# An attention block of 16 images on one core: a projection's products split five and seven, with an operand's placement, a Newton iteration, gating and bias additions at other units

## The chip, the cores and the metric

One core of a Trainium2 chip runs the whole program. The metric is the device time of one execution in microseconds (us). The engines are TensorE (PE, with its weight loads shown as PEld), VectorE (DVE), ScalarE (ACT), GpSimd (POOL) and SyncE (SP), which issues the transfers.

## The reference

For each of 16 images of 1024 tokens and 512 channels: a group norm over 32 groups of 16 channels, SiLU, a projection to queries, keys and values of 8 heads of 64, softmax attention within each head, an output projection with a bias, and the input added back.

```python
xn = jax.nn.silu(group_norm(x, gn_scale, gn_offset))
q, k, v = jnp.split(jnp.einsum('bxyc,cd->bxyd', xn, w_qkv), 3, axis=-1)
sim = jnp.einsum('bhdi,bhdj->bhij', q * HEAD_CH ** -0.5, k)      # per head
out = jnp.einsum('bhij,bhdj->bhid', jax.nn.softmax(sim, axis=-1), v)
return jnp.einsum('bxyd,dc->bxyc', out, w_out) + b_out + x
```

## The kernel before

Every operand of a product is held as two f16 halves, a high and a low part; a product of two such operands over 512 channels is twelve matmuls (4 blocks of channels, 3 combinations of parts).

An image is 4 **steps**, one for each pair of heads, and a step is 16 **units**: `(s, u)` is unit u of step s, and an image has 64 of them. Each engine has its own instruction list, written out by hand in the same unit order, and semaphores tie the lists together. What the units hold:

- PE: every unit computes 4 matmuls of **scores** into one of two slots of `ST` (`scores`, L1318 and L1319) and multiplies the probabilities of the unit two before by V (`times_v`, 18 small matmuls into `PV`, L1348). Two units, an even one and the odd one after it, share one **side job** (`side`, L1203): one projection of twelve matmuls into the bank `SD`, for queries or keys ("qk"), values ("v") or the output ("out"). `part=0` runs in the even (first) unit, `part=1` in the odd (second) one. The even unit also has the **maxima** (`top_use`, L1218): four matmuls on half the rows into `TP` and the other slot of `ST`, from which the softmax's shift is taken. Eight units of an image have transposes as well: `x_in` to channel-major at (0,1), (0,5), (0,7), (0,9) (L1276), and the attention output at (0,3), (2,3), (2,11), (3,7) (L1283).
- ACT: two exponentials a unit (`P32` in f32, L740, and `Ph` in f16, L743), the high half of a side job in the odd unit (QK L697, V L702), the copies out of transposes, and the SiLU's `z` and `th` (L724, L731).
- DVE: the low half of the probabilities for keys of the first half (L976), the side job's low half (L864, L869, L876), both maxima reductions (L919, L926), the sums of `PV` (`sums`, L984 to L986), SiLU's gating (L962), the output's low half (L897).
- POOL: the low half of the probabilities for the second half (L620), normalising (L630), the next image's group statistics with Newton steps for the inverse root (`newton`, L568 to L575, then `coefficients`, L581 to L592), the SiLU result's halves (`high_xn` L603, `low_xn` L597), and the bias on the residual (`add_bias`, L608).
- SP: all transfers, in one list: loads of `x_in` (`load_x`, L415: each waits until the transposes before it have read the one buffer), residual loads (L421), stores (L437), `place` (L448 and L451: six transfers inside SBUF that put the next pair's queries and keys where the scores read them), the rows of shifts (L457, L461) and one copy of V (L468).

The waits on which the order turns: an odd unit's scores wait for the exponentials of the even unit before (the slot is the same); an even unit's maxima wait for the exponentials of the odd unit before; after a unit with transposes of the output, the maxima wait for the DVE's L897, and stand behind the first part of the side job. `exponentials` of unit v wait for the POOL's L620 of unit v-2. `silu_z` and `silu_tanh` of block i wait for `low_xn` of block i-2. SP runs its list strictly in order.

Images are counted from 0. Statistics, SiLU and the first projections in an image belong to the next image, so they run in images 0 to 14, 15 times; the output projection in steps 0 and 1 belongs to the image before.

Tables of unit numbers (L157 to L164) say where statistics, Newton steps, `z`, `th`, gating and bias additions stand. The loop is over two images; the program starts with steps 0 and 1 of the first and ends with the rest of the last two.

Of the kernel before, what the change touches and what calls it, by code (L numbers as in the profile page):

```python
# [30 lines left out]
RSQRT_GUESS = float(0x5F3759DF)  # L31
NEWTON = 3
PIECES = 2 * CC
NORMED_MAX = float(GROUP * TOK) ** 0.5
Q_SCALE, K_SCALE, V_SCALE = 3, 4, 5
Q_HI, Q_LO, K_HI, K_LO = (0, 1), 2, (3, 4), 5
# [76 lines left out]
def unit_part(step, u, last=False):  # L113


    return [("part", u % TB, u // TB)] if last and step == 3 else []
# [39 lines left out]

BN_AT = {(0, 7): (0, 2), (0, 9): (4, 6), (0, 11): (1, 3), (0, 12): (5,), (0, 13): (7,)}  # L157
DEVIATION_AT = (1, 2)
AGGREGATE_AT, NEWTON_AT = (0, 14), (1, 5)
Z_AT = [(1, 8), (1, 10), (1, 12), (1, 14), (2, 2), (2, 4), (2, 8), (2, 10)]  # L160
TANH_AT = [(1, 9), (1, 11), (1, 12), (2, 0), (2, 2), (2, 6), (2, 8), (2, 10)]
GATE_AT = [(1, 11), (1, 13), (1, 15), (2, 1), (2, 3), (2, 7), (2, 9), (2, 11)]
BIAS_AT = {(3, 4): 0, (3, 6): 1, (3, 10): 2, (3, 12): 3}
LATE_BIAS_AT = {(1, 0): 4, (1, 4): 5, (1, 8): 6, (1, 10): 7}  # L164


def halves_at(step, u):
# [69 lines left out]
def conv_attention(nc, x, gamma, beta, w_qkv, w_out, b_out, out):  # L237
# [4 lines left out]
    with ctx:  # L242
# [154 lines left out]
        def _(sp):  # L397
# [72 lines left out]
            def step(b, s, cnt, first=False, last=False):  # L470
                for u in range(16):
                    for use in unit_part(s, u, last):
                        cnt.passed(use)
                    if u % 2 == 0:
                        for use in unit_job(s, u, first, last):
                            cnt.passed(use)
                    if s == 0 and not last:
                        if u in (1, 5, 7):
                            load_x(b + 1, (1, 5, 7).index(u) + 1)
                    if s == 0 and u == 12:  # L480
                        move_v(b)
                    if s == 1 and u == 0 and not first:
                        load_res(b - 1, 7)
                    if s == 2 and u == 4:
                        for t in range(0 if last else 4):
                            load_res(b, t)
                    if last and s in (1, 2) and u == 2:
                        load_end(s - 1)
                    if u == 5 and not (last and s == 3):
                        place((s + 1) % 4, cnt)  # L490
                    if s == 3 and u == 14 and not isinstance(b, int):
                        load_x(b + 2, 0)
                    for pair, qb in unit_shift(s, u, last):
                        if qb == 7:
                            place_shift(b, pair, 1)
                    for pair, qb in unit_shift(s, u - 2, last):
                        if qb == 3:
                            place_shift(b, pair, 0)
                    if u % 2 == 1:
                        for use in unit_job(s, u, first, last):  # L500
                            if use[0] == "out":
                                store(b - 1, use[1], cnt.side)
                                if 1 <= use[1] <= 3:
                                    load_res(b - 1, use[1] + 3)
# [10 lines left out]
            with nc.Fori(0, B // 2 - 1, engines=[sp.engine], hint_back_edge=True) as two:  # L515
                b, now = two * 2, cnt.later(two * 2)
# [22 lines left out]
        def _(pool):  # L539
# [20 lines left out]
                pool.wait_ge(dev_step, 2 * image + 2)  # L560
                nc.gpsimd.tensor_tensor(vd, dev2, mv[:, :, 1], ALU.add).then_inc(dev_ready, 1)

            def newton(image):

                n = 4 * NEWTON * (image - 1)
                pool.wait_ge(guess_ready, image + 1)
                for i in range(0, 4 * NEWTON, 4):
                    nc.gpsimd.tensor_tensor(nt[:, 0, :], root, root, ALU.mult).then_inc(newton_step, 1)  # L568
                    pool.wait_ge(newton_step, n + i + 1)
                    nc.gpsimd.tensor_tensor(nt[:, 1, :], nt[:, 0, :], half_v, ALU.mult).then_inc(newton_step, 1)  # L570
                    pool.wait_ge(newton_step, n + i + 2)
                    nc.gpsimd.tensor_tensor(nt[:, 0, :], three_halves, nt[:, 1, :], ALU.subtract
                                            ).then_inc(newton_step, 1)
                    pool.wait_ge(newton_step, n + i + 3)
                    nc.gpsimd.tensor_tensor(root, root, nt[:, 0, :], ALU.mult).then_inc(newton_step, 1)  # L575
                    pool.wait_ge(newton_step, n + i + 4)
# [17 lines left out]
            def low_xn(image, par, i):  # L594
                c, half = i % CC, i // CC
                pool.wait_ge(xn_hi, PIECES * image + i + 1)
                nc.gpsimd.tensor_tensor(xn[:, par, c, half, 1], z[:, i % 2], xn[:, par, c, half, 0],  # L597
                                        ALU.subtract).then_inc(xn_lo, 1)

            def high_xn(image, par, i):  # L600
                c, half = i % CC, i // CC
                pool.wait_ge(xn_f32, PIECES * image + i + 1)
                nc.gpsimd.tensor_tensor(xn[:, par, c, half, 0], z[:, i % 2], ones[:].to_broadcast([P, HALF]), ALU.mult  # L603
# [31 lines left out]
            def step(b, s, par, first=False, last=False):  # L635
                for u in range(16):
                    v = 16 * s + u
                    if not (first and v == 0):
                        low_probs(b, v - 1)
                    if v % 4 == 3 and not (first and v == 3):  # L640
                        normalise(b, v // 4 - 1)
                    if (s, u) == DEVIATION_AT and not last:
                        deviations(b + 1, TOPS_TO_MEAN + Count.PER_IMAGE["top"] * b)
                    if (s, u) == NEWTON_AT and not last:
                        newton(b + 1)
                        coefficients(b + 1)
                    high, low = halves_at(s, u)
                    if (low and not last) or ((s, u) in BIAS_AT and not last) or ((s, u) in LATE_BIAS_AT and not first):
                        pool.wait_ge(lo_dve, UNITS * b + v)
                    if not last:  # L650
                        for i in high:
                            high_xn(b + 1, 1 - par, i)
                        for i in low:
                            low_xn(b + 1, 1 - par, i)
                    if (s, u) in BIAS_AT and not last:
                        add_bias(b, BIAS_AT[s, u])
                    if last and s == 2 and u >= TB:
                        add_bias_end(u - TB)
                    if (s, u) in LATE_BIAS_AT and not first:
                        add_bias(b - 1, LATE_BIAS_AT[s, u])  # L660

            deviations(0, 1)
            for i in range(PIECES):
                low_xn(0, 0, i)
# [3 lines left out]
            with nc.Fori(0, B // 2 - 1, engines=[pool.engine], hint_back_edge=True) as two:  # L668
                b = two * 2
# [17 lines left out]
        def _(act):  # L687
# [31 lines left out]
            def silu_z(image, par, i):  # L719
                c, tokens = i % CC, bass.ts(i // CC, HALF)  # L720
                act.wait_ge(coef_ready, image + 1)

                wait(act, xn_lo, PIECES * image + i - 1)
                nc.scalar.activation(z[:, i % 2], X[:, par, c, tokens], ACT.Identity, scale=az[:, c:c + 1],  # L724
                                     bias=bz[:, c:c + 1])

            def silu_tanh(image, par, i):
                c, tokens = i % CC, bass.ts(i // CC, HALF)

                wait(act, xn_lo, PIECES * image + i - 1)  # L730
                nc.scalar.activation(th[:, i % 2], X[:, par, c, tokens], ACT.Tanh, scale=ah[:, c:c + 1],  # L731
# [21 lines left out]
            def step(b, s, par, cnt, first=False, last=False):  # L753
                for u in range(16):
# [12 lines left out]
                    for use in turns if output_turned(s, u + 1) else []:  # L767
                        turned(use, image_of(use, b, s), 1 - par, cnt)
                    if (s, u) in Z_AT and not last:
                        silu_z(b + 1, 1 - par, Z_AT.index((s, u)))  # L770
                    if (s, u) in TANH_AT and not last:
                        silu_tanh(b + 1, 1 - par, TANH_AT.index((s, u)))
                    for use in unit_max(s, u, last) + unit_stats(s, u, last):
# [14 lines left out]

            for n, use in enumerate([None] * PIECES + JOBS_PROLOGUE):
                if use is None:  # L790
# [42 lines left out]
        def _(dve):  # L833
# [167 lines left out]
            def step(b, s, par, cnt, first=False, last=False):  # L1001
# [38 lines left out]
                for use in unit_job(s, 15, first, last):  # L1040
# [12 lines left out]
                                                op0=ALU.mult, op1=ALU.max))  # L1053
            then(nc.vector.scalar_tensor_tensor(out=bound[:], in0=absg[:], scalar=NORMED_MAX, in1=absb[:],
                                                op0=ALU.mult, op1=ALU.add))
# [139 lines left out]
        def _(pe):  # L1195
            PASSES = [(c, i, j) for c in range(CC) for i, j in ((0, 0), (0, 1), (1, 0))]

            def three_passes(bank, stationary, moving, part, pieces=None):

                for c, i, j in PASSES if part is None else PASSES[:6] if part == 0 else PASSES[6:]:  # L1200
                    if pieces is not None and i + j == 0:
                        pe.wait_ge(xn_lo, pieces + c + 1)
                    ins = nc.tensor.matmul(bank, stationary(i, c), moving(j, c),  # L1203
                                           start=(c == 0 and i + j == 0), stop=(c == CC - 1 and i == 1))
                return ins
# [233 lines left out]
            with nc.Fori(0, B // 2 - 1, engines=[pe.engine], hint_back_edge=True) as two:  # L1439
                b, now = two * 2, cnt.later(two * 2)  # L1440
# [48 lines left out]
```

## Time and profile before

| | |
|---|---|
| median of 3 runs | 3549.29 us (3547.53 to 3552.13) |
| the profiled execution, its own time | 3555.4 us |
| its span, first to last instruction | 3553.7 us |
| PE busy | 3437.8 us, 97% of the span |
| DVE, ACT, POOL busy | 82%, 76%, 58% |
| mean granted TensorE clock | 0.994 |
| DMA, share of 16 engines | 25.9% on SP's queue |

The chain that ended last lies on PE for 61% of the span, on "issue" for 13%, POOL 9%, DVE 5%, ACT 4%, DMA 4%, SP 3%. Busy shares are a mean over the span, and a matmul's end in the profile is modelled: one of 512 columns shows 0.38 us, while the next starts 0.216 us after it. So PE's waits are read from the starts of its instructions.

### The profile page before, as it was taken

The numbers are of one execution on the slowest core, as the hardware profiler recorded it, in microseconds if no ns is written. First come the engines' busy times: TensorE is split into PE (matmuls) and PEld (weight loads), VectorE is DVE, ScalarE is ACT, GpSimd is POOL, SyncE is SP. The second block draws the span as 40 slices with busy tenths as digits, with TensorE's granted clock in tenths as the row PEclk, the third lists the DMA queues.
The fourth block names the chain that finished last, engine by engine and source line by source line (L and its number), as shares of the span: only waits on it lengthen the run. The fifth ranks groups of instructions, "written<-read, shape, count | busy, mean of one in ns | idle before, by whom it ended". The sixth has DMA issues, their size and how long they took to land.

```text
span 3553.7 us, 90056 instructions
## 1 busy us (share of the span) xinstructions
PE 3437.8 (97%) x31822; PEld 1894.5 (53%) x31822; DVE 2910.8 (82%) x3949; ACT 2710.1 (76%) x2883; POOL 2068.3 (58%) x1998
## 2 busy tenths in 40 slices
PE   5899999999999999999999999999999999999998
PEld 2455555555555555555555555555555555555554
DVE  8787878878788787887878878787887878888777
ACT  3687877878778787787877878787787877878776
POOL 1464655647556474664747556475564756646556
PEclk8999999999999999999999999999999999999999
DMA  2213313232132222323122131321322213232231
GB/s 99 71 37 78 88 31 103 54 87 65 37 101 54 83 66 53 84 57 96 51 74 82 42 101 43 96 71 37 101 53 83 66 45 92 53 93 57 51 93 40
DMA packets 180060, 245.79 MB, mean 69 GB/s; under 512 B 51488, under 2 KB 84256, under 8 KB 179616
## 3 DMA queue, kind: packets, MB, share of 16 engines
q1 hardware_dynamic: 179616, 239.94, 25.9%
q8 instruction: 271, 4.44, 0.6%
q14 instruction: 173, 1.42, 0.1%
HBM read 88.35 MB, written 33.82 MB: 34 GB/s over the span
## 4 chain that ended last, share of the span: by engine, by line
PE 61%; issue 13%; POOL 9%; DVE 5%; ACT 4%; DMA 4%; SPq 3%; POOLq 0%; DVEq 0%; ACTq 0%
PE SD L1203 24%; PE PV L1348 13%; PE ST L1318 8%; PE ST L1319 8%; PE TP L1218 5%; POOL Pl L620 5%; DMA x_in<-in_x 2%; SPq L448 2%; PE ST L1276 1%; PE ST L1283 1%; ACT Ph L743 1%; ACT P L740 1%; SPq L451 1%; DVE Pl L976 1%; POOL O L630 1%
## 5 line engine op out<-in xcount | busy, mean ns | idle before, releaser
L620 POOL TENSOR_TENSOR Pl<-P,Ph 128x512 f16<-128x512 f32 x1024 | 1334.8, 1304 | 1175.7 <-ACT Ph L743 1169.5
L740 ACT ACTIVATE P<-ST,cns 128x1024 f32<-128x1024 f32 x1024 | 1140.8, 1114 | 733.2 <-PE ST L1319 680.5
L743 ACT ACTIVATE Ph<-ST,cns 128x1024 f16<-128x1024 f32 x1024 | 1133.9, 1107 | 0.0
L976 DVE TENSOR_TENSOR Pl<-P,Ph 128x512 f16<-128x512 f32 x1024 | 864.5, 844 | 74.5 <-ACT Ph L743 69.7
L1348 PEld LDWEIGHTS PV<-V,Ph 128*128 128x128 f16 x10240 | 760.6, 97 | 264.0 <-issue 118.1
L1348 PE MATMUL PV<-V,Ph 128*128 128x129 f16 (+2 forms) x10240 | 864.0, 210 | 10.1 <-DVE pv_sum L986 3.8
L1348 PE MATMUL PV<-V,Pl 128*128 128x65 f16 x8192 | 832.6, 192 | 3.0 <-issue 3.0
L1318 PE MATMUL ST<-QK 128*128 128x512 f16 x2048 | 776.6, 379 | 15.8 <-ACT Ph L743 9.7
L1319 PE MATMUL ST<-QK 128*128 128x512 f16 x2048 | 776.3, 379 | 0.0
L1348 PEld LDWEIGHTS PV<-V,Pl 128*128 128x128 f16 x8192 | 721.8, 98 | 65.0 <-issue 0.5
L1203 PE MATMUL SD<-X,wq 128*128 128x512 f16 x3036 | 740.9, 380 | 14.6 <-DVE wq L1092 9.2
L926 DVE TENSOR_REDUCE mx<-ST 128x1 f32<-128x1024 f32 x512 | 623.4, 1218 | 22.4 <-PE ST L1218 20.9
L919 DVE TENSOR_REDUCE mx<-TP 128x1 f32<-128x1024 f32 x512 | 620.4, 1212 | 0.0
L1203 PEld LDWEIGHTS SD<-X,wq 128*128 128x128 f16 x3036 | 278.5, 98 | 337.5 <-issue 26.8
L1203 PE MATMUL SD<-wq,X 128*128 128x512 f16 x1488 | 362.6, 380 | 5.6 <-DVE wq L1092 3.3
L1203 PE MATMUL SD<-wo,OT 128*128 128x512 f16 x1440 | 352.0, 381 | 0.0
L1218 PE MATMUL TP<-QK 64*128 64x512 f16 x1024 | 316.8, 389 | 22.1 <-ACT Ph L743 13.3
L1318 PEld LDWEIGHTS ST<-QK 128*128 128x128 f16 x2048 | 201.4, 98 | 220.6 <-ACT Ph L743 39.9
L1218 PE MATMUL ST<-QK 64*128 64x512 f16 x1024 | 317.4, 390 | 0.0
L864 DVE SCALAR_TENSOR_TENSOR QK<-SD,sc,QK 128x512 f16<-128x512 f32 x253 | 189.6, 749 | 143.1 <-ACT QK L697 119.3
L1319 PEld LDWEIGHTS ST<-QK 128*128 128x128 f16 x2048 | 199.6, 97 | 171.3 <-issue 0.3
L630 POOL TENSOR_TENSOR O<-pv_sum,den 128x256 f32<-128x256 f32 x256 | 240.1, 938 | 1.5 <-DVE pv_sum L986 1.5
(135 smaller groups left out, 2763.3 us busy)
## 6 DMA issues: line engine op xcount, KB each, us to landing
QK<-QK SPq DMA_DIRECT2D x384, 256.0 KB, 4.7
x_in<-in_x SPq DMA_DIRECT2D x61, 512.0 KB, 3.8
res<-in_x SPq DMA_DIRECT2D x120, 256.0 KB, 3.7
out<-res SPq DMA_DIRECT2D x120, 256.0 KB, 3.0
V<-V SPq DMA_DIRECT2D x16, 1040.0 KB, 6.5
QK<-shift_rows SPq DMA_DIRECT2D x256, 64.0 KB, 2.9
V<-in_L_conv_w_qkv SPq DMA_DIRECT2D x4, 768.0 KB, 10.4
shift_rows<-ms SPq DMA_DIRECT2D x128, 2.0 KB, 3.2
```

The source lines that it names most:

```text
L620: nc.gpsimd.tensor_tensor(Pl[:, v % 4, HALF:], P32[:, v % 2, HALF:], Ph[:, v % 4, HALF:], ALU.subtract).then_inc(lo_pool, 1)
L630: nc.gpsimd.tensor_tensor(O32[:, pair % 2, 4 * q:4 * q + 4, rows_of(hh)], pv_sum[:, half % 2], den[:, half % 2, :].unsqueeze(2).to_broadca ...
L740: nc.scalar.activation(P32[:, v % 2, :], ST[:, slot, :], ACT.Exp, scale=cns[:, 0:1])
L743: nc.scalar.activation(Ph[:, v % 4, :], ST[:, slot, :], ACT.Exp, scale=cns[:, 0:1]).then_inc(exp_done, 1)
L919: nc.vector.reduce_max(mx[:, 0, qb:qb + 1], TP[:], AX.X).then_inc(top_drained, 1)
L926: nc.vector.reduce_max(mx[:, 1, qb:qb + 1], ST[:, slot], AX.X).then_inc(top_read, 1)
L976: nc.vector.tensor_tensor(Pl[:, v % 4, 0:HALF], P32[:, v % 2, 0:HALF], Ph[:, v % 4, 0:HALF], ALU.subtract).then_inc(lo_dve, 1)
L1203: ins = nc.tensor.matmul(bank, stationary(i, c), moving(j, c), start=(c == 0 and i + j == 0), stop=(c == CC - 1 and i == 1))
L1218: ins = nc.tensor.matmul(bank[:, bass.ts(kh, HALF)], QK[r, q_hi, block], QK[r, k_hi, bass.ts(kh, HALF)], start=True, stop=True)
L1318: nc.tensor.matmul(dst, QK1[:, at, 1, kb], QK1[:, at, 0, bass.ts(q, HALF)], start=True, stop=False)
L1319: ins = nc.tensor.matmul(dst, QK2[:, at, 1, kb], QK2[:, at, 0, bass.ts(q, HALF)], start=False, stop=True)
L1348: ins = nc.tensor.matmul(PV[:, cols], stationary, moving, start=kb == qb == n == 0, stop=kb == TB - 1, skip_group_check=True)
```

## The change

1. `three_passes` gives the first part of a side job five matmuls and the second seven, instead of six and six (this holds for all jobs in two parts).
2. `place` stands at u = 8 in SP's list instead of u = 5.
3. The three Newton steps, one block at (1,5), stand one each at (1,4), (1,5), (1,6); the coefficients follow the last.
4. The first five `z`, `th` and gating entries move to other units; the later three stay.
5. The bias additions of blocks 4 to 7 move from (1,0), (1,4), (1,8), (1,10) to (0,14), (1,0), (1,2), (1,8).

No operation is added or removed.

```diff
+FIRST_PART = 5
...
-AGGREGATE_AT, NEWTON_AT = (0, 14), (1, 5)
-Z_AT = [(1, 8), (1, 10), (1, 12), (1, 14), (2, 2), (2, 4), (2, 8), (2, 10)]
-TANH_AT = [(1, 9), (1, 11), (1, 12), (2, 0), (2, 2), (2, 6), (2, 8), (2, 10)]
-GATE_AT = [(1, 11), (1, 13), (1, 15), (2, 1), (2, 3), (2, 7), (2, 9), (2, 11)]
+AGGREGATE_AT = (0, 14)
+NEWTON_AT = [(1, 4), (1, 5), (1, 6)]
+Z_AT = [(1, 7), (1, 8), (1, 10), (1, 12), (2, 0), (2, 4), (2, 8), (2, 10)]
+TANH_AT = [(1, 8), (1, 9), (1, 11), (1, 14), (2, 2), (2, 6), (2, 8), (2, 10)]
+GATE_AT = [(1, 9), (1, 11), (1, 13), (1, 15), (2, 3), (2, 7), (2, 9), (2, 11)]
...
-LATE_BIAS_AT = {(1, 0): 4, (1, 4): 5, (1, 8): 6, (1, 10): 7}
+LATE_BIAS_AT = {(0, 14): 4, (1, 0): 5, (1, 2): 6, (1, 8): 7}
...
-                    if u == 5 and not (last and s == 3):
+                    if u == 8 and not (last and s == 3):
                         place((s + 1) % 4, cnt)
...
-            def newton(image):
+            def newton(image, step):
...
-                for i in range(0, 4 * NEWTON, 4):
+                for i in (4 * step,):
...
-                    if (s, u) == NEWTON_AT and not last:
-                        newton(b + 1)
+                    if (s, u) in NEWTON_AT and not last:
+                        newton(b + 1, NEWTON_AT.index((s, u)))
+                    if (s, u) == NEWTON_AT[-1] and not last:
                         coefficients(b + 1)
...
-                for c, i, j in PASSES if part is None else PASSES[:6] if part == 0 else PASSES[6:]:
+                for c, i, j in PASSES if part is None else PASSES[:FIRST_PART] if part == 0 else PASSES[FIRST_PART:]:
```

SP's list in step 0 of an image in the loop, from the load of the third `x_in` to the store that follows (L415 loads `x_in`, L448 and L451 are `place`, L437 stores, L421 loads a residual). Before:

```order
88 L415 ISA [waits xt_filled]
89 L415 DMA x_in<-in_x 128x2x512
90 L443 REGISTER_ALU
91 L448 DMA QK<-QK 64x2x1024 [waits side_drained]
92 L448 DMA QK<-QK 64x2x1024 x3
93 L451 DMA QK<-QK 64x2x1024 x2
94 L234 REGISTER_ALU
95 L437 DMA out<-res 128x512 [waits side_drained]
96 L234 REGISTER_ALU
97 L415 ISA [waits xt_filled]
98 L415 DMA x_in<-in_x 128x2x512
```

With the change (line numbers are two higher here):

```order
88 L417 DMA x_in<-in_x 128x2x512
89 L236 REGISTER_ALU
90 L439 DMA out<-res 128x512 [waits side_drained]
91 L236 REGISTER_ALU
92 L417 ISA [waits xt_filled]
93 L417 DMA x_in<-in_x 128x2x512
94 L236 REGISTER_ALU
95 L439 DMA out<-res 128x512 [waits side_drained]
96 L236 REGISTER_ALU
97 L423 ISA [waits stored0]
98 L423 DMA res<-in_x 128x512
99 L445 REGISTER_ALU
```

The six transfers of `place` now follow the fourth load of `x_in`, a second store and a residual load.

POOL's list around the Newton steps, step 1 (L568 to L575 are one step, L620 the probabilities' low half). Before, from the end of the first of three steps to the first coefficient:

```order
35 L572 TENSOR_TENSOR nt<-gn,nt 128x4
36 L575 TENSOR_TENSOR gn<-gn,nt 128x4
37 L568 TENSOR_TENSOR nt<-gn 128x4
38 L570 TENSOR_TENSOR nt<-nt,gn 128x4
39 L572 TENSOR_TENSOR nt<-gn,nt 128x4
40 L575 TENSOR_TENSOR gn<-gn,nt 128x4
41 L581 TENSOR_TENSOR gn<-gam,gn 128x4
```

With the change:

```order
32 L577 TENSOR_TENSOR gn<-gn,nt 128x4
33 L622 TENSOR_TENSOR Pl<-P,Ph 128x512
34 L570 TENSOR_TENSOR nt<-gn 128x4
35 L572 TENSOR_TENSOR nt<-nt,gn 128x4
36 L574 TENSOR_TENSOR nt<-gn,nt 128x4
37 L577 TENSOR_TENSOR gn<-gn,nt 128x4
38 L622 TENSOR_TENSOR Pl<-P,Ph 128x512
39 L570 TENSOR_TENSOR nt<-gn 128x4
```

A low half of the probabilities (L622 there) now stands between any two Newton steps.

## Rows read from the trace of the kernel before

**Rows 1.** Waits of PE by line and releaser, 95-3550 us: total, times, longest.

```profile
PE ST L1276 <- DMA x_in<-in_x: 20.7, 15, 2.7
PE TP L1218 <- ACT Ph L743: 13.3, 22, 0.8
PE ST L1318 <- ACT Ph L743: 9.7, 14, 1.3
```

**Rows 2.** Timeline, image 7, SP: start, duration, instruction.

```profile
1629.98 0.38 SPq L415 DMA_DIRECT2D x_in<-in_x  x1
1630.47 4.32 SPq L448 DMA_DIRECT2D QK<-QK  x4
...
1638.17 0.56 SPq L415 DMA_DIRECT2D x_in<-in_x  x1
```

**Rows 3.** Timeline, image 7, PE in unit (0,9): idle and releaser in brackets.

```profile
1641.79 0.38 PE L1319 MATMUL ST<-QK 128*128 128x512 f16 x1
1643.99 1.06 PE L1276 MATMUL ST<-ident,x_in 128*128 128x128 f32 x8 [1.83 <-DMA x_in<-in_x]
```

**Rows 4.** Transfers into x_in, 95 to 3550 us.

```profile
DMA to landing us min/median/max: 3.3/3.8/6.9
```

**Rows 5.** Windows after two stalls: PE, PEld, DVE, ACT, POOL busy, clock, DMA.

```profile
343.40:346.80 3.40, 3.40 (x13) 2.24 (x14) 0.00 (x0) 1.02 (x1) 0.70 (x1) 0.52 0.01 5
1210.00:1213.40 3.40, 3.33 (x13) 2.07 (x14) 0.00 (x0) 1.09 (x2) 1.16 (x1) 0.57 0.01 5
```

**Rows 6.** Timeline, image 7, units (1,5) to (1,8): POOL, ACT, then PE.

```profile
1684.88 0.20 POOL L568 TENSOR_TENSOR nt<-gn 128x4 f32<-128x4 f32 x1
...
1690.36 2.28 POOL L620 TENSOR_TENSOR Pl<-P,Ph 128x512 f16<-128x512 f32 x2
...
1691.63 1.11 ACT L740 ACTIVATE P<-ST,cns 128x1024 f32<-128x1024 f32 x1 [2.57 <-POOL Pl L620]
...
1692.27 0.38 PE L1318 MATMUL ST<-QK 128*128 128x512 f16 x1
...
1696.45 0.38 PE L1318 MATMUL ST<-QK 128*128 128x512 f16 x1
```

**Rows 7.** Timeline, image 7, units (1,13) to (1,15): ACT, then PE.

```profile
1709.47 0.81 ACT L724 ACTIVATE z<-X,gn 128x512 f32<-128x512 f32 x1 [0.58 <-POOL X L597]
...
1712.10 0.38 PE L1318 MATMUL ST<-QK 128*128 128x512 f16 x1
...
1716.00 0.38 PE L1318 MATMUL ST<-QK 128*128 128x512 f16 x1
```

**Rows 8.** Timeline, image 7, an undisturbed pair, (0,12) and (0,13).

```profile
1653.28 0.38 PE L1318 MATMUL ST<-QK 128*128 128x512 f16 x1
...
1655.36 1.11 ACT L743 ACTIVATE Ph<-ST,cns 128x1024 f16<-128x1024 f32 x1
...
1655.51 1.46 PE L1203 MATMUL SD<-X,wq 128*128 128x512 f16 x6
...
1656.59 0.10 PEld L1318 LDWEIGHTS ST<-QK 128*128 128x128 f16 x1
1656.80 0.38 PE L1318 MATMUL ST<-QK 128*128 128x512 f16 x1
...
1659.64 0.10 PEld L1318 LDWEIGHTS ST<-QK 128*128 128x128 f16 x1
1659.67 0.38 PE L1318 MATMUL ST<-QK 128*128 128x512 f16 x1
```

**Rows 9.** Timeline, last image: scores that wait for the exponentials.

```profile
3481.17 1.11 ACT L743 ACTIVATE Ph<-ST,cns 128x1024 f16<-128x1024 f32 x1
...
3482.33 0.39 PE L1318 MATMUL ST<-QK 128*128 128x512 f16 x1 [0.64 <-ACT Ph L743]
```

**Rows 10.** Timeline, image 7, the maxima of (2,12), after output transposes.

```profile
1761.34 1.21 DVE L897 TENSOR_TENSOR OT<-ST,OT 128x1024 f16<-128x1024 f32 x1
...
1762.68 0.40 PE L1218 MATMUL TP<-QK 64*128 64x512 f16 x1 [0.16 <-DVE OT L897]
```

## The prediction

> **What bounds the kernel now.** The page shows TensorE busy nearly throughout, but a matmul's end there is modelled, so I read the starts of PE's instructions, and PE's waits by releaser, before anything else.
>
> An undisturbed pair of units shows the rhythm [rows 8]. The first unit runs from 1653.28 to 1656.80, 3.52 us; the second to 1659.67, 2.87 us; the pair takes 6.39 us with matmuls back to back. Six matmuls of the side job span 1.46 us with a last one of 0.38 us, so they start 0.216 us apart. Where nothing waits, PE is the bound, and 5 and 7 instead of 6 and 6 moves 0.216 us from one unit to the other and changes no sum. What can be gained is PE's waits and nothing else.
>
> Three of them return in every image. *First*, in unit (0,9) the transposes wait for x_in: 20.7 us in 15 waits [rows 1]. SP shows why: the load for these transposes is issued at 1638.17, after the transfers of `place`, four of which alone take 4.32 us to issue from 1630.47 on [rows 2], and it lands while theirs are in flight. PE's last scores start at 1641.79, the transposes at 1643.99 [rows 3]; undisturbed it would be 0.22 us later, so 1.98 us are lost where the wait view counts 1.83 (the modelled end hides 0.15). *Second*, unit (1,8) runs from 1692.27 to 1696.45, 4.18 us for 3.52. POOL begins its Newton block at 1684.88 and reaches the next low halves at 1690.36; ACT's exponentials have waited 2.57 us for them when they start at 1691.63 [rows 6], and PE's maxima wait for ACT (part of the 13.3 us in [rows 1]). *Third*, unit (1,14) runs from 1712.10 to 1716.00, 3.90 us for 3.52: in (1,13) ACT's `z` waits 0.58 us for POOL's `low_xn`, then `th` follows at once, and the exponentials, the side job's high half and PE's next side job are all late [rows 7].
>
> **The change part by part.** *Placing.* In steps 0 and 1 the stores between u = 5 and u = 8 pace SP, so the six transfers really move by about two units. In step 0 the load for (0,9) is then issued as soon as the transposes of (0,7) have read the buffer, some 2 us into that unit, and lands after a median of 3.8 us, at most 6.9 in the whole trace [rows 4]. Both groups of transposes stand right behind a unit's scores, so from the end of one to the start of the next there is a pair of units without transposes, 6.39 us: the load is there 2 us or more early by the median, and only the longest of the trace, which was one of those behind `place`, would be late. What is removed: 20.7 us, 0.15 us more in each of 15 images (2.3), and the clock. After the two longest stalls the granted clock of 3.40 us is 0.52 and 0.57 [rows 5], the lower level for most of it, costing 3.40 x 0.48 + 3.40 x 0.43 = 3.1 us. **Together -26.1 us.** What is late next: `place` itself. Its transfers now end about two units later, near (0,11); ACT overwrites their source first in (0,13), a margin of some two units, and in steps 2 and 3 nothing paces SP between the two places, so there `place` stays where it was. The second store, the residual load and the shift rows that it now precedes or follows are needed one to several units later.
>
> *Newton steps.* The block of 1690.36 - 1684.88 = 5.48 us [rows 6] is cut by two low halves, so ACT gets its buffers on time: its 19 operations take 0.29 us each, a step of four 1.2 us, and a unit of POOL has that free beside one low half (1.14 us in the x2 row). The seven coefficients follow the third step and end 1 to 1.5 us into (1,7), and `z`, moved to (1,7), runs on ACT only after that unit's exponentials. **-0.66 x 15 = -9.9 us.**
>
> *z, th, gating.* The pair `z` and `th` leaves (1,12); `th` gets a unit of its own. Walking the list with 0.81 us for each [rows 7], a `z` finds its `low_xn` done or waits some 0.4 us before a second unit's exponentials; in (1,13) 0.58 us of waiting and a `th` of like length behind it cost PE 0.38 us, so a wait alone should cost nothing. **-0.38 x 15 = -5.7 us.** From both sides: all of it, or nothing if the wait costs as much as now. The bias additions only move: the same four POOL operations meet DVE's work in other units. The nearest row for a late DVE operation is 0.16 us [rows 10]; once an image, for or against, that is 2.4 us, and I take 0.
>
> *Five and seven.* Two costs. The second unit's scores start 0.216 us earlier after the first's and wait for its exponentials. These end at 1655.36 + 1.11 = 1656.47; the scores now start at 1656.80 and would start at 1656.58: 0.11 us, where 0.33 were [rows 8]. A released score starts 0.05 us after the exponential [rows 9], so 0.06 us remain and nothing is lost as long as ACT is punctual; from both sides it is 0, or up to 0.22 where ACT is late in a first unit. Once an image I expect about 0.1: **+1.5 us**. In a second unit the first weight load now starts 0.21 us ahead of its matmul (1656.59 and 1656.80) and would start 0.06 us ahead; after the small PV matmuls, at 1659.64 and 1659.67, a lead of 0.03 us is enough [rows 8], so I take 0 for it and keep the rest as a rival. A rule speaks against the change here: the Trainium skill (TensorE: Matmul & The Clock Gate, LDWEIGHTS (loading the stationary operand)) puts a load at its columns over 1.2 in ns, 107 ns for 128. By that rule, as an estimate, 0.05 us would be missing in each of 480 pairs, 24 us, the sum would be -11 us and the time 3538; the trace's 0.03 us does not agree with it. Behind the transposes of the output the maxima stand after the first part of the side job, which is one matmul shorter, while DVE's L897 is no earlier: (2,12) already waits 0.16 us for it [rows 10]. Four such units an image lose between 0 and 0.22 us each; the one in the rows would lose all of it, others have slack, so I take 0.09 each, **0.35 x 15 = +5.3 us**.
>
> **Sum.** -26.1 - 9.9 - 5.7 + 1.5 + 5.3 = -34.9 us. The profiled execution took 3555.4 us, so its like would take 3520.5; the median of the runs shown is 6.1 us lower, 3549.3, and I forecast **3514 us**, with a range of its own from 3504 (no new waits, and small gains I did not count) to 3524.
>
> **The rivals.**
> - *Weights too late* (the other side): if a load needs the lead it has now, 0.21 us, each of 480 pairs (32 an image, 15 images) loses 0.15 us, 72 us, and the result is 3586, slower by 1%. (The page's rule, above, is the same mechanism at a lower price.) It decides at a loss of 0.073 us a pair (34.9 / 480). For it: the 0.21 us lead is what the odd unit always shows. Against: the 0.03 us lead. 3%.
> - *Exponentials late in first units*: PE waits for ACT before odd scores in only 14 places now [rows 1], but 0.06 us of slack is little. A loss of 0.05 us in half of the pairs costs 12 us: 3526. 10%.
> - *x_in still late*: the load for (0,7) has 0.22 us less time, since its transposes stand behind seven matmuls now and the pair's second unit begins earlier. If half of the first gain comes back there, 3527. 7%.
> - *The SiLU chain waits elsewhere*: `th` of block 0 now ends about 1.5 us into (1,9) (3.19 us of exponentials and twice 0.81, less a unit of 3.30), and DVE stands still for it; maxima and a side job could be late in (1,10). Then the second and third gains are lost: 3530. 6%.
> - *`place` too late*, or never moved: if ACT waits 1 us for it in (0,13) and (1,13) of each image, 30 us come back: 3544, no change. 2%.
>
> **How the numbers follow.** The forecast has 72%. Faster by over 0.2% (7 us, about what a measurement of this kernel can tell from no change) is 72 + 10 + 7 + 6 = 95%; no change 2%, slower 3%. The range reaches from 3504 to 3530: it takes in the forecast's own range and the three rivals that stay below 3531, and leaves out the rest.
>
> **What would show it.** Right: no wait of PE for x_in in (0,9), and `place` issued behind the second store; (1,8) and (1,14) as long as (1,10), 3.3 us; odd scores about 0.11 us after the exponentials' end with the pair still 6.39 us; waits for L897 grown in (2,4), (2,12), (3,8). Wrong: a pair longer than 6.39 us throughout, a wait for x_in in (0,7), or ACT's `z` or L697 waiting on POOL or on `place`.

## The result and the profile after

The change takes 3515.84 us, the median of 4 runs (3513.7 to 3518.0), beside 3550.71 us of the kernel before (4 runs, 3547.53 to 3556.14): a ratio of 0.990, with a 95% interval from 0.9883 to 0.9917. It is faster by 34.9 us, and the forecast was 3514 us. Its profiled execution took 3518.0 us with a span of 3516.3 us, 37.4 us less than the profiled execution before.

The page of the kernel after, busy times and the chain that ended last by engine:

```profile
PE 3431.8 (98%) x31822; PEld 1883.9 (54%) x31822; DVE 2909.2 (83%) x3949; ACT 2710.5 (77%) x2883; POOL 2071.2 (59%) x1998
...
PE 93%; DVE 3%; ACT 1%; issue 1%; DMA 1%; SPq 0%; POOL 0%; DVEq 0%; ACTq 0%
```

PE's busy time fell by 6.0 us only; the rest was idle time. PE now holds 93% of the chain, where it held 61%, and "issue" 1%, where it held 13%. Line numbers here are two higher than before in SP's part and in POOL's operations, and three higher in the parts of DVE, ACT and PE.

Waits of PE after, 95 to 3515 us, by line and releaser (total, times, longest):

```profile
PE ST L1321 <- ACT Ph L746: 12.1, 17, 1.3
PE TP L1221 <- ACT Ph L746: 4.3, 7, 0.6
PE TP L1221 <- DVE OT L900: 3.7, 9, 1.1
PE PV L1351 <- DVE pv_sum L989: 3.7, 14, 0.3
PE ST L1321 <- DMA QK<-shift_rows: 2.7, 4, 1.8
```

Against [rows 1], the row of x_in, 20.7 us, is gone. The maxima wait 4.3 us for ACT and not 13.3, odd scores 12.1 us and not 9.7.

Placing. Image 7 after, SP from the load for unit (0,9) on, then PE in that unit:

```profile
1614.15 0.38 SPq L417 DMA_DIRECT2D x_in<-in_x  x1
...
1617.81 3.81 SPq L450 DMA_DIRECT2D QK<-QK  x4
1621.66 2.09 SPq L453 DMA_DIRECT2D QK<-QK  x2
...
1619.98 0.38 PE L1322 MATMUL ST<-QK 128*128 128x512 f16 x1
1620.20 1.04 PE L1279 MATMUL ST<-ident,x_in 128*128 128x128 f32 x8
```

The load is now issued 3.66 us ahead of `place`, and the transposes follow the last scores by 0.22 us, as the prediction said they would undisturbed; in [rows 3] it was 2.20 us. In the window from 1619 to 1623 us the granted clock is 1.00, the 2.4 GHz level.

Newton steps. Image 7 after, POOL and ACT in units (1,4) to (1,7), then PE's starts of (1,8) and (1,9):

```profile
1657.64 0.67 POOL L570 TENSOR_TENSOR nt<-gn 128x4 f32<-128x4 f32 x1 [0.62 <-DVE gn L945]
...
1660.96 0.19 POOL L570 TENSOR_TENSOR nt<-gn 128x4 f32<-128x4 f32 x1
...
1662.46 1.16 POOL L622 TENSOR_TENSOR Pl<-P,Ph 128x512 f16<-128x512 f32 x1 [0.47 <-PE PV L1351]
...
1666.65 1.11 ACT L743 ACTIVATE P<-ST,cns 128x1024 f32<-128x1024 f32 x1 [1.19 <-PE ST L1322]
...
1668.67 0.38 PE L1321 MATMUL ST<-QK 128*128 128x512 f16 x1
...
1671.98 0.38 PE L1321 MATMUL ST<-QK 128*128 128x512 f16 x1
```

A low half stands between the steps, the exponentials of (1,7) wait for PE's scores and no longer for POOL, and (1,8) takes 1671.98 - 1668.67 = 3.31 us, where [rows 6] show 4.18.

SiLU. Image 7 after, ACT's `z` in (1,13), then PE's starts of (1,14) and (1,15):

```profile
1685.12 0.81 ACT L727 ACTIVATE z<-X,gn 128x512 f32<-128x512 f32 x1 [0.49 <-POOL X L599]
...
1687.84 0.38 PE L1321 MATMUL ST<-QK 128*128 128x512 f16 x1
...
1691.15 0.38 PE L1321 MATMUL ST<-QK 128*128 128x512 f16 x1
```

`z` waits 0.49 us for `low_xn`, as it waited 0.58 in [rows 7], but no `th` follows it, and (1,14) takes 3.31 us and not 3.90.

Five and seven. Image 7 after, the pair (0,12) and (0,13) of [rows 8]:

```profile
1629.68 0.38 PE L1321 MATMUL ST<-QK 128*128 128x512 f16 x1
...
1631.76 1.11 ACT L746 ACTIVATE Ph<-ST,cns 128x1024 f16<-128x1024 f32 x1
...
1632.91 0.10 PEld L1321 LDWEIGHTS ST<-QK 128*128 128x128 f16 x1 [0.26 <-ACT Ph L746]
...
1632.99 0.38 PE L1321 MATMUL ST<-QK 128*128 128x512 f16 x1
...
1636.07 0.38 PE L1321 MATMUL ST<-QK 128*128 128x512 f16 x1
```

The units take 3.31 and 3.08 us, the pair 6.39 us as before. The odd scores start 0.12 us after the exponentials end at 1632.87. Their first weight load is itself released by the exponentials and leads by 0.08 us, not by the 0.21 us of [rows 8], and nothing is lost.

Summed over the 16 images, from the starts of PE's scores in the two traces, the pairs of units changed so (after less before, us; a pair is named by its first unit):

| term of the prediction | predicted | measured |
|---|---|---|
| placing, pair (0,8) | -26.1 | -26.1 |
| Newton steps, pairs (1,6) and (1,8) | -9.9 | -10.4 (-1.8 and -8.6) |
| z, th, gating, pair (1,14) | -5.7 | -5.7 |
| late exponentials in first units | +1.5 | +1.5 (+1.0 in (0,0), +0.5 in (2,0)) |
| maxima behind output transposes: (2,4), (2,12), (3,8), (0,4) | +5.3 | +3.4 (+0.4, +2.1, +1.6, -0.7) |
| not named: (2,0) and (2,8) of image 14 / (0,2), (3,2), the start | 0 | +2.2 / -2.5 |

The pairs (1,10) and (1,12) lost 0.3 us together, every other one changed by 0.1 us at most. Late exponentials cost 0.07 us in (0,0) of each image from 1 to 14 and in (2,0) of every second one: there the odd scores start 0.05 us after the exponentials end. The -1.8 us of (1,6) and the -0.7 us of (0,4) belong to image 0 alone.

### The profile page after: what moved, and what is told of

The parts are those of the page before. It is cut to its first block, busy times and chain, and to the rows that moved or that the text cites. A ratio compares the mean times of both kernels' runs of the same rounds, so it can differ in the third digit from the quotient of the medians.

```text
span 3516.3 us, 90049 instructions
## 1 busy us (share of the span) xinstructions
PE 3431.8 (98%) x31822; PEld 1883.9 (54%) x31822; DVE 2909.2 (83%) x3949; ACT 2710.5 (77%) x2883; POOL 2071.2 (59%) x1998
## 4 chain that ended last, share of the span: by engine, by line
PE 93%; DVE 3%; ACT 1%; issue 1%; DMA 1%; SPq 0%; POOL 0%; DVEq 0%; ACTq 0%
PE SD L1206 36%; PE PV L1351 21%; PE ST L1321 12%; PE ST L1322 12%; PE TP L1221 8%; PE ST L1279 2%; PE ST L1286 1%; ACT Ph L746 1%; DVE pv_sum L989 1%; DMA shift_rows<-ms 1%; ACT P L743 1%; PE SD L1268 0%; DMA QK<-shift_rows 0%; DVE OT L900 0%; DVE wq L1095 0%
## 5 line engine op out<-in xcount | busy, mean ns | idle before, releaser
L622 POOL TENSOR_TENSOR Pl<-P,Ph 128x512 f16<-128x512 f32 x1024 | 1329.9, 1299 | 1128.0 <-ACT Ph L746 908.7
L979 DVE TENSOR_TENSOR Pl<-P,Ph 128x512 f16<-128x512 f32 x1024 | 872.3, 852 | 62.6 <-ACT Ph L746 58.5
L1321 PE MATMUL ST<-QK 128*128 128x512 f16 x2048 | 777.3, 380 | 17.0 <-ACT Ph L746 12.1
L922 DVE TENSOR_REDUCE mx<-TP 128x1 f32<-128x1024 f32 x512 | 620.6, 1212 | 0.0
L1221 PE MATMUL TP<-QK 64*128 64x512 f16 x1024 | 316.6, 389 | 16.1 <-DVE mx L922 6.7
```

The source lines that it names most:

```text
L622: nc.gpsimd.tensor_tensor(Pl[:, v % 4, HALF:], P32[:, v % 2, HALF:], Ph[:, v % 4, HALF:], ALU.subtract).then_inc(lo_pool, 1)
L922: nc.vector.reduce_max(mx[:, 0, qb:qb + 1], TP[:], AX.X).then_inc(top_drained, 1)
L979: nc.vector.tensor_tensor(Pl[:, v % 4, 0:HALF], P32[:, v % 2, 0:HALF], Ph[:, v % 4, 0:HALF], ALU.subtract).then_inc(lo_dve, 1)
L1221: ins = nc.tensor.matmul(bank[:, bass.ts(kh, HALF)], QK[r, q_hi, block], QK[r, k_hi, bass.ts(kh, HALF)], start=True, stop=True)
L1321: nc.tensor.matmul(dst, QK1[:, at, 1, kb], QK1[:, at, 0, bass.ts(q, HALF)], start=True, stop=False)
```

## Experiments

Each ran beside the kernel before on the same chip; the ratio is to that one. The runs of the change are those of the first comparison, so where an experiment differs from the change by a few us, the pairs of units carry the reading.

**Placing alone** (e1), on the kernel before:

```diff
-                    if u == 5 and not (last and s == 3):
+                    if u == 8 and not (last and s == 3):
```

> The kernel before with one edit: place at u = 8. Theory (three separate stalls, each removed by its own part): the waits of PE for x_in in (0,9) go, with 0.15 us of hidden end each and the clock, 26 us, so about 3524 us; units (1,8) and (1,14) stay at 4.17 and 3.90 us. Rival (the balance of the two units is what counts, and the load is hidden anyway): at most 10 us less, above 3540. Rival (place too late): L697 in (0,13) waits for place, and the time stays within 7 us of before.

Measured: 3530.64 us beside 3551.91 us, ratio 0.9938 (0.9924 to 0.9952). By pairs of units the profile gives what was expected, -26.1 us in (0,8), and 0 in (1,8) and (1,14); (0,2), (2,0), (2,2) and (2,8) are longer by 0.5 to 1.5 us each, some 4 us together, in part by waits for the shift rows (5.1 us, 3.7 before). By medians it is less: -21.3 us. The profiled execution of before, against which the 26.1 us stand, lies 4.7 us above the median of its runs.

**The tables alone** (e2), the change without its other two parts:

```diff
-FIRST_PART = 5
+FIRST_PART = 6
...
-                    if u == 8 and not (last and s == 3):
+                    if u == 5 and not (last and s == 3):
```

> The kernel before with the tables alone: Newton steps, z, th, gating and bias additions as in the change, six and six, place at u = 5. Theory: (1,8) and (1,14) fall to 3.52 us, 0.66 + 0.38 us in 15 images, about 16 us less, 3535 us; the waits for x_in stay at some 20 us. Rival (ACT's work is only moved, so it is late elsewhere): other units of steps 1 and 2 grow and less than 7 us is gained.

Measured: 3530.37 us, ratio 0.9941 (0.9928 to 0.9955), better than expected. (1,6), (1,8) and (1,14) gained 16.2 us together, as in the change; the rest came from the stall that this kernel still has. PE's wait for x_in here, 95 to 3510 us:

```profile
PE ST L1279 <- DMA x_in<-in_x: 16.1, 19, 1.4
```

That is 16.1 us in 19 waits, four of them now in (0,7), against 20.7 us in 15 [rows 1]. In images 1 to 14 unit (0,9) took from 4.49 to 8.30 us in the profiled execution before, the two longest with the clock at the lower level behind the stall [rows 5], and from 4.34 to 5.30 here. So the stall is no fixed price, and a gain that consists of removing it differs from one execution to another by some microseconds. Most runs fit this: those of the kernel before lie between 3542.0 and 3561.3 us in the last comparison, those of the change between 3513.7 and 3518.0. But the runs of e8 below, whose stall is the longest, lie within 3.4 us, so why the runs of a kernel spread stays open.

**Newton steps alone** (e6), on the kernel before, with `newton` cut as in the change:

```diff
-AGGREGATE_AT, NEWTON_AT = (0, 14), (1, 5)
+AGGREGATE_AT = (0, 14)
+NEWTON_AT = [(1, 4), (1, 5), (1, 6)]
```

> The kernel before with nothing but the Newton steps cut into three, one each in (1,4), (1,5), (1,6). By the theory the cut alone removes the late exponentials of (1,7) and the wait of (1,8): that unit comes down from 4.18 us to 3.5, 0.66 x 15 = -10 us, and (1,14) stays at 3.90, since the moved z and th are not here: about 3541, 3537 to 3545. The rival, that POOL's load and not the block is what delays the low halves (so that the steps' cut needs the moved z or gating beside it): (1,8) stays above 3.8 us and the time at 3547 to 3553.

Measured: 3538.04 us, ratio 0.9964 (0.9952 to 0.9977). (1,6) and (1,8) gained 1.8 and 8.7 us, (1,14) 0.0; x_in's waits were 20.5 us. Image 7, PE's starts of (1,8) and (1,9):

```profile
1680.12 0.38 PE L1321 MATMUL ST<-QK 128*128 128x512 f16 x1
...
1683.64 0.38 PE L1321 MATMUL ST<-QK 128*128 128x512 f16 x1
```

The unit takes 3.52 us again, the length of an undisturbed first unit in [rows 8]. The cut alone is the cause, and the moved `z` has no part in it.

**The block back in the change** (e7):

```diff
-NEWTON_AT = [(1, 4), (1, 5), (1, 6)]
+NEWTON_AT = [(1, 5)]
...
-                for i in (4 * step,):
+                for i in range(0, 4 * NEWTON, 4):
```

> The change with its Newton steps back in one block at (1,5), z, th and gating where the change has them. By the theory (1,8) waits again, 0.4 to 0.7 us an image, 6 to 10 us over the change: 3521 to 3527, with (1,14) still short. z of the first block now stands in (1,7) behind coefficients that end later, so the wait can also be larger: up to 3535. The rival, that the moved z and gating made room for the block: 3514 to 3518.

Measured: 3523.91 us (3523.61 to 3526.29), 8.1 us over the change; ratio 0.9927 (0.9914 to 0.9940). Image 7, ACT and POOL in (1,7), then PE's starts of (1,8) and (1,9):

```profile
1671.36 1.11 ACT L743 ACTIVATE P<-ST,cns 128x1024 f32<-128x1024 f32 x1 [2.01 <-POOL Pl L622]
...
1669.64 2.72 POOL L622 TENSOR_TENSOR Pl<-P,Ph 128x512 f16<-128x512 f32 x2
...
1672.56 0.38 PE L1321 MATMUL ST<-QK 128*128 128x512 f16 x1
...
1676.25 0.39 PE L1321 MATMUL ST<-QK 128*128 128x512 f16 x1
```

The exponentials wait 2.01 us for POOL's low halves again, and (1,8) takes 3.69 us; over all images (1,6) and (1,8) lose 1.8 and 6.6 us. The rival that the other moves made room for the block falls.

**The bias additions back in the change** (e12):

```diff
-LATE_BIAS_AT = {(0, 14): 4, (1, 0): 5, (1, 2): 6, (1, 8): 7}
+LATE_BIAS_AT = {(1, 0): 4, (1, 4): 5, (1, 8): 6, (1, 10): 7}
```

> The change with its bias additions back at (1,0), (1,4), (1,8), (1,10). By the theory they cost nothing either way (0, plus or minus 2.4 us): 3513 to 3518, with (1,14) at 3.31 us. The rival, that taking POOL's addition away from (1,10), not the moved z and th, is what brought (1,14) down, has 0.3 to 0.4 us of it back in each of 15 images: 3520 to 3523. A later addition also makes a later store, so that a longer path to place in step 1 is possible: up to 3525.

Measured: 3527.76 us (3526.92 to 3529.91), 11.9 us over the change and outside everything that was expected; ratio 0.9930 (0.9913 to 0.9947). By pairs nearly all of it lies in (1,14): +11.1 us, 0.71 to 0.87 us in each of the images 1 to 14, and 0 in image 0, which has no addition there. Image 7, POOL in (1,11) and (1,13), ACT and DVE in (1,13), PE in (1,14):

```profile
1683.31 1.74 POOL L610 TENSOR_TENSOR res<-res,bias 128x512 f32<-128x512 f32 x1
...
1689.72 1.15 POOL L599 TENSOR_TENSOR X<-z,X 128x512 f16<-128x512 f32 x1
...
1690.90 0.81 ACT L727 ACTIVATE z<-X,gn 128x512 f32<-128x512 f32 x1 [1.51 <-POOL X L599]
...
1689.79 1.62 DVE L979 TENSOR_TENSOR Pl<-P,Ph 128x512 f16<-128x512 f32 x1
...
1692.90 1.21 DVE L922 TENSOR_REDUCE mx<-TP 128x1 f32<-128x1024 f32 x1
...
1694.17 0.40 PE L1221 MATMUL TP<-QK 64*128 64x512 f16 x1 [0.54 <-DVE mx L922]
```

The addition, listed at (1,10), takes 1.74 us in (1,11) and puts POOL back so far that `low_xn` ends at 1690.87, 1.35 us into (1,13) (which starts at 1689.52), where it ends 0.32 us into that unit in the change. `z` waits 1.51 us for it, no longer 0.49, and the exponentials of (1,13) end 1.12 us into (1,14). PE's maxima there wait longer still, for the DVE, and this wait ends last: beside `low_xn` the DVE's low half (L979) takes 1.62 us, where the change, with `low_xn` nearly done, has

```profile
1683.92 1.16 POOL L599 TENSOR_TENSOR X<-z,X 128x512 f16<-128x512 f32 x1 [0.63 <-DVE Pl L979]
...
1684.90 0.73 DVE L979 TENSOR_TENSOR Pl<-P,Ph 128x512 f16<-128x512 f32 x1
```

The gating and the maxima reduction (L922) stand behind it; the reduction ends at 1694.11, 1.51 us into (1,14). In images 1 to 14 these rows repeat, with 1.62 us there and 0.72 or 0.73 us in the change. In the kernel before the same addition stood at the same place and (1,14) lost 0.38 us: the `z` there was that of block 2, which waits for `low_xn` of block 0; with the change it is that of block 3, which waits for that of block 1. So the -5.7 us need both moves together: with the moved entries and the old bias the pair (1,14) is 11.1 - 5.7 = 5.4 us worse than in the kernel before. The bias move on the kernel before, by itself, was not tried.

**Five and seven alone** (e3), on the kernel before, with 5 in place of 6 in `three_passes`:

```diff
-                for c, i, j in PASSES if part is None else PASSES[:6] if part == 0 else PASSES[6:]:
+                for c, i, j in PASSES if part is None else PASSES[:5] if part == 0 else PASSES[5:]:
```

> The kernel before with five and seven alone. Theory: no sum changes, a plain pair stays at 6.39 us; the maxima behind transposes of the output wait for DVE's L897 in (2,4), (2,12), (3,8), 3 to 6 us over 15 images, and where ACT is late in a first unit, (1,8) and (1,14), the next scores wait some 0.2 us each, so 5 to 12 us slower, 3555 to 3562. Rival (the balance is the gain): faster by more than 7 us, below 3543.

Measured: 3556.0 us (11 runs), ratio 1.0012 (1.0003 to 1.0021): slower by some 4 us. PE's wait for the DVE's L897 here, 95 to 3505 us:

```profile
PE TP L1218 <- DVE OT L897: 5.6, 16, 1.1
```

Before it was 1.7 us in 3 waits. By pairs (2,4) lost 2.0, (2,12) 2.4, (3,8) 1.6 and (0,0) 1.0 us, and (2,0) 0.5 us in the even images up to 12. The profiled execution is the slowest of the 11. The waits of scores expected in (1,8) and (1,14) left no mark: these pairs changed by -0.1 and 0.0 us.

**The change with six and six** (e4), `FIRST_PART = 6`:

> The changed kernel with six and six again. Theory: the waits for L897 in (2,4), (2,12), (3,8) and the 0.07 us waits of scores go, 4 to 7 us less than the change, about 3511 us. Rival (with ACT's new tables the five and seven is needed): units of steps 1 and 2 grow, and it is slower than the change by more than 5 us, above 3521.

Measured: 3511.45 us (3510.67 to 3514.46), ratio 0.9888 (0.9873 to 0.9903): 4.4 us better than the change, with the same gains in (0,8), (1,8) and (1,14). The two intervals overlap, but the pairs agree: against the change (2,4), (2,12), (3,8) and (0,0) get 1.2, 2.6, 1.6 and 1.0 us back, and (2,0) 0.5 us in the even images up to 12, 6.9 us in all; (0,4) of image 0 takes 0.8 us more. What (2,0) and (2,8) of image 14 have over the kernel before does not go, so its 2.2 us are not the price of five and seven; (2,8) has it in e1 and not in e7 or e12, so it does not follow the change.

**The change with four and eight** (e5), `FIRST_PART = 4`, which goes past the exponentials' end:

> The changed kernel with four products in the first unit and eight in the second. Theory (the exponentials of the first unit, which end 3.18 us after its start, are the limit; a released score starts 0.05 us later): a first unit would be 3.09 us without a wait, so it is held at 3.23 us, 0.14 us in about 360 of the 480 pairs (not after the sums or the transposes of the output), 52 us, and up to 10 us more behind transposes of the output: 3565 to 3585 us, with a plain first unit of 3.23 to 3.25 us. Rival (weight loads need more lead than 0.05 us): first units of 3.28 us or more, above 3590. Rival (no limit there): within 10 us of the change.

Measured: 3584.9 us (3583.41 to 3586.88), ratio 1.0088 (1.0073 to 1.0103), 69 us over the change. Image 7, the pair (0,12) and (0,13):

```profile
1660.55 0.38 PE L1321 MATMUL ST<-QK 128*128 128x512 f16 x1
...
1662.62 1.11 ACT L746 ACTIVATE Ph<-ST,cns 128x1024 f16<-128x1024 f32 x1
...
1663.78 0.10 PEld L1321 LDWEIGHTS ST<-QK 128*128 128x128 f16 x1 [0.47 <-ACT Ph L746]
1663.79 0.39 PE L1321 MATMUL ST<-QK 128*128 128x512 f16 x1
...
1667.09 0.38 PE L1321 MATMUL ST<-QK 128*128 128x512 f16 x1
```

The exponentials end at 1663.73, the scores start 0.06 us later, and four side matmuls from 1662.78 on would have let them start at 1663.64: 0.15 us lost in a pair of 6.54 us, some 72 us in 480 pairs. The scores start 0.01 us after their weight load does. The second unit takes 3.30 us, which is the 2.87 us of [rows 8] and two more matmuls of 0.216 us. So the bound of this cut is ACT alone, and a load that cannot go ahead costs nothing here that the rows show. The load's row shows 0.10 us, near the 107 ns that the rule of the Trainium skill (TensorE: Matmul & The Clock Gate, LDWEIGHTS (loading the stationary operand)) gives for 128 columns. But the matmul does not start that much later, so the estimate of 24 us that the prediction made from it does not come true.

**`place` at u = 6 and at u = 7** (e8, on the kernel before; e11, on the change):

```diff
-                    if u == 5 and not (last and s == 3):
+                    if u == 6 and not (last and s == 3):
```

```diff
-                    if u == 8 and not (last and s == 3):
+                    if u == 7 and not (last and s == 3):
```

> The kernel before with place at u = 6 instead of 5. Theory (the fourth load of x_in waits on SP behind the issue of place, some 6.8 us): place now starts behind the first store, some 2 us later than before, the load behind it goes out up to 1.5 us later, and the waits in (0,9) grow: 10 to 25 us slower than before, 3560 to 3577. Rival (a later place is better by itself, since its transfers are out of the way of the third load): faster than before by 5 us or more.

> The change with place at u = 7. In step 0 what counts by the theory is only whether the load for (0,9) stands ahead of place in SP's list. It does at u = 8 and not at u = 6; at u = 7 the load is issued first in the list too, unless the list's load comes behind u = 7's transposes: then as the change, 3513 to 3518, with no x_in wait. If place is then issued before that load, x_in waits again at (0,9), 1.4 to 2.5 us an image: 3535 to 3560.

Measured: u = 6 takes 3568.17 us, ratio 1.0042 (1.0028 to 1.0055), slower than before; u = 7 takes 3516.75 us (3514.93 to 3518.7), ratio 0.9903 (0.9889 to 0.9918), as the change. For u = 6 SP in image 7, then PE's wait for x_in, 95 to 3550 us:

```profile
1632.94 3.33 SPq L448 DMA_DIRECT2D QK<-QK  x4
1636.31 2.30 SPq L451 DMA_DIRECT2D QK<-QK  x2
1638.88 0.41 SPq L415 DMA_DIRECT2D x_in<-in_x  x1
...
PE ST L1276 <- DMA x_in<-in_x: 28.5, 15, 2.4
```

For u = 7 SP in image 7, then how long this load of x_in takes to land:

```profile
1614.88 0.38 SPq L417 DMA_DIRECT2D x_in<-in_x  x1
1615.37 4.13 SPq L450 DMA_DIRECT2D QK<-QK  x4
...
DMA to landing us min/median/max: 3.7/3.7/3.7
```

With u = 6 the load still stands behind `place`, only later, and x_in waits 28.5 us. With u = 7 `place` begins 0.49 us behind the load, moves beside it all the way, and the load takes 3.7 us, no longer than with u = 8 (3.6 us). Not the overlap of the two counts but which is issued first.

**A wait that both kernels share** (e9 on six and six, e10 on five and seven). In u = 2 of each step the maxima stand behind V's products. Those wait for the DVE's sums. Image 7 after, unit (1,2), DVE and PE:

```profile
1649.54 0.55 DVE L989 TENSOR_REDUCE pv_sum<-PV 128x192 f32<-128x384 f32 x1
...
1650.14 0.10 PEld L1351 LDWEIGHTS PV<-V,Ph 128*128 128x128 f16 x1 [0.56 <-DVE pv_sum L989]
```

The edit puts the maxima in front, and the load of the second `x_in` one unit later:

```diff
-    return 2 if output_turned(step, u) else 1 if u == 2 else 0
+    return 2 if output_turned(step, u) else 0
...
-                        if u in (1, 5, 7):
-                            load_x(b + 1, (1, 5, 7).index(u) + 1)
+                        if u in (2, 5, 7):
+                            load_x(b + 1, (2, 5, 7).index(u) + 1)
```

> The changed kernel with six and six, the maxima ahead of the products with V in the units (s,2) too, and the second load of x_in behind the row of shifts in SP's list. Theory (in (s,2) PV waits 0.24 us for DVE's sums, which the maxima can cover, as they do in the units 6, 10 and 14; with six and six they wait some 0.07 us for ACT's high half): 0.17 us in 4 units of 15 images, 10 us, and 1 to 2 us from the scores of (0,4): 3498 to 3503, beating both kernels. Rival (the maxima wait for ACT as long as the sums would have taken): same as six and six alone, 3509 to 3514.

> The same two edits on the changed kernel with five and seven. Theory: ACT's exponentials of the second unit end earlier against the next unit's start, so the high half is there at 0.70 us and the maxima at 0.96 us do not wait: 0.24 us in 4 units of 15 images, 14 us, and 1 to 2 us from (0,4), with the 4 to 5 us of five and seven kept: 3498 to 3503, no different from the one with six and six. Rival: no gain, 3514 to 3518.

Measured: 3494.41 us (3493.1 to 3495.48) with six and six, ratio 0.9833 (0.9819 to 0.9846); 3495.43 us (3493.85 to 3498.95) with five and seven, ratio 0.9838 (0.9825 to 0.9852). Both beat the change and the kernel before, and by more than expected; these two cannot be told apart. With six and six (e9), the same unit (1,2):

```profile
1639.80 0.40 PE L1221 MATMUL TP<-QK 64*128 64x512 f16 x1
...
1640.36 0.23 PE L1351 MATMUL PV<-V,Ph 128*128 128x129 f16 x1
```

The maxima fill the time in which the sums are made, and V's products start without a wait. Against e4 the pairs (0,2), (1,2), (2,2) and (3,2) gain 6.3, 3.8, 4.5 and 1.1 us, of which 2.4 us in (0,2) belong to image 0; (2,0) gains 2.0 us in image 14 alone. What of it belongs to the moved load was not tried by itself.

## Why the prediction was right

*Placing*: right in mechanism and size. The 26.1 us of waits, hidden ends and clock are what the pair (0,8) shows, in the change as in e1, and e8 with e11 show that the order of issue is the cause. What the step did not say is that the 20.7 us are one execution's, the same from which the -26.1 us are counted: by medians the part is worth 21 to 22 us (e1).

*Newton steps*: right; -10.4 us for -9.9, shown from both sides by e6 and e7.

*z, th, gating*: the size is right, and so is the reason for the 0.49 us that `z` waits here: without a `th` behind it they cost nothing. The step that failed beside it is "the bias additions only move ... I take 0": in the change's order of `z` the move of the addition out of (1,10) is worth 11.1 us (e12), and without it the -5.7 us would have been a loss. The sum came out since both were made. Where I bounded the addition by the nearest late DVE operation, 0.16 us, I looked at what it meets and not at what is queued behind it on POOL, and what that then meets: `low_xn` came to run beside the DVE's low half.

*Five and seven*: the 0.12 us between exponentials and scores is the predicted 0.11; the late exponentials cost 1.5 us, as predicted, in (0,0) and (2,0). The weight loads cost 0, as taken. The maxima behind output transposes cost what was predicted, though not in four units: (2,4), (2,12) and (3,8) lose 5.4 us to five and seven (e4, the change against six and six), and (0,4) nothing in images 1 to 14. The table shows 3.4 us for 5.3 because two other things stand in the same row: the tables alone shorten (2,4) and (2,12) by 0.8 and 0.5 us (e2), a gain that the prediction did not name, and (0,4) of image 0 is 0.7 us shorter. By pairs the whole part costs 6.9 us (e4) for 6.8 predicted; by medians 4.4 us (e4) or about 4 us (e3). So this part of the change is a loss, as the prediction said.

*The rivals*: none came true. No wait for x_in in (0,7) or anywhere else; the SiLU chain waits as foreseen, without cost; no undisturbed pair is longer than 6.39 us, so none pays for its weights. Of "exponentials late in first units" e5 shows the point from which it decides: one matmul further, and it costs 0.15 us in nearly every pair. "x_in still late" and "the SiLU chain waits elsewhere" each have a relative that does happen, e2's four waits in (0,7) and e12.

*The sum*: forecast -34.9 us, measured -34.9 us by medians and -37.4 us by the two profiles. That it fits so closely is partly luck: the prediction took the waits of one execution, which lies 4.7 us above the median, off the median of the runs, and the tables' gain in (2,4) and (2,12) and the small changes in (0,2), in image 14 and at the start were not in the sum.

## What to carry to other kernels

When several tables move at once, cost each move in the order that the others make, and ask what is queued behind a moved operation on its own engine: an addition that looked free held up 0.7 to 0.9 us an image as soon as its neighbours moved. A load that PE needs belongs ahead of bulk transfers in the issuing list; half a microsecond was enough here (e11), and their overlap then did no harm. Before a job is cut unevenly, compare its end with the release that the next scores wait for: down to that point the cut cost little here, and the one matmul past it cost 0.15 of its 0.216 us in nearly every pair (e5).

## What the runs showed that was not expected

- A load of x_in takes 3.7 us to land with `place` issued 0.49 us behind it (e11), and took 5.68 us in image 7 before, issued at 1638.17 us with all of `place` in front of it [rows 2].
- A weight load released together with its matmul delays it by nothing that the rows show: leads of 0.08 us (after) and 0.01 us (e5), with the load's own row at 0.10 us.
- A stall behind a transfer is spread widely: unit (0,9) took 4.49 to 8.30 us in one execution, though every image issues the same list. The runs of the kernels without the stall (the change, e1, e4, e5, e7, e9 to e12) lie within 2.4 to 5.1 us of each other, those of the kernel before within 7.9 to 19.3 us, depending on the comparison; e8, with its longer stall and 3.4 us, does not fit.
- An operation of the DVE took 1.62 us with POOL's `low_xn` beside it and 0.73 us without (e12 and the change, L979), and this, more than the `z` that waited, is what PE's maxima in (1,14) waited for.
